# Constant matmuls in the tensor engine's waits around a second layer's front, and a table fill moved to another queue

## The chip, the cores and the metric

The kernel runs on one core of a Trainium2 chip. Its engines each run a program of their own and meet in semaphores: TensorE (PE) multiplies, VectorE (DVE), ScalarE (ACT) and GpSimd (POOL) do elementwise work, SyncE (SP) mostly issues transfers; ACT and POOL issue some too. The metric is the device time of one execution in microseconds (us); of several runs the median counts. A second, profiled execution gives a trace. PE's clock has two levels, 1.2 and 2.4 GHz; the trace reports the granted level as a share of the higher one.

## What is computed

Two layers over x of 2048 tokens by 128, each x + s(xn) * silu(f(xn)) with xn the layer-normalized x.

```python
x = L0_attn_x; xn = _layernorm(x)
s = _L0_attn_ref(xn, W)                    # linear attention: elu+1 of q and k, one KV matrix
g = _silu(_L0_ffn_ref(xn, gate, w0, w1, wo))  # 64 experts, each token goes to its best 2
x = x + s * g; xn = _layernorm(x)          # second layer
s = _L1_attn_ref(xn, ...)                  # 16 heads of 8: compressed blocks, 2 selected blocks, window of 32
g = _silu(_L1_ffn_ref(xn, ...))            # tanh of three dense matrices
x = x + s * g
```

## The kernel before

Tokens stand in 16 tiles of 128, four to a group (NG = 4 groups of GW = 512). All instructions stand in the order in which they are written, engine by engine; nothing reorders them but PE's own pairing of weight loads and multiplications. All matmuls that the change touches or adds are float32, and each shows in the trace as two instructions.

*First layer, choice of experts.* SP loads x in four parts. Per group DVE sums up statistics, POOL takes the inverse root, DVE (`inverse`) and ACT (`norm`) normalize two tiles each, PE turns them (`turn_tokens`), ACT copies, PE makes the gate's logits (`logits`), DVE picks two experts for each token and writes one-hot rows (`choose`), PE counts ranks from them (`ranks`), and DVE computes the row of the scratch table `xs_rows` that each token goes to (`place`, which ends at L889). POOL then scatters: 32 indirect transfers, eight a group (L437). The table must first be filled with zero rows and an index that lies outside; that is one transfer of 3,640 KB from the zero rows `zrows` (L337), and POOL waits for it (`xs_init`). `qkv` needs W0, which SP loads ahead of the fill. Behind it SP loads the rest of the constants, the expert weights of the first 16 experts and the second layer's small weights.

*Experts.* When all rows are scattered, SP loads them four experts at a time, PE runs through 64 experts, ACT and DVE gate between two products, and POOL scatters results to `yt_rows` (L464).

*Second layer's front.* SP loads the two results of each token back in four parts (`yg`, semaphores `yg_in`). DVE adds them, except for the last group, which PE adds in PSUM (bank 6, two matmuls of 512 columns). Gating, residual and statistics follow, then `turn_tokens` and `projections` alternate: eight of these, each with two matmuls of 512 columns; DVE `rotate`s each (L1021), POOL adds (L534) and multiplies (L539). Then dense part, values, the choice of two blocks on DVE (`imp_mm` to `pos_set`) and the masks (L1072, L1074; `selm_set`).

*Scores.* A loop over s of 64 steps of 32 queries: PE `scores(s)`, ACT copies, DVE maxima (L1142), POOL subtracts (L554), ACT exponentials, DVE turns the probabilities (L1150), PE `values` from s = 8 (PV_AT) on. In steps 2 to 6 PE also makes one block of compressed values a step, and in step 3 the last group's values and gates. Scores alternate between PSUM banks 0-1 and 2-3; values use 4 and 5.

## Time and profile before

| | us |
|---|---|
| median of three runs | 384.82 |
| lowest, highest run | 378.11, 386.53 |
| profiled execution, its own time | 375.57 |
| its span, first to last instruction | 373.7 |
| PE busy (share of the span) | 290.3 (78%) |
| DVE busy | 250.9 (67%) |
| POOL busy | 259.1 (69%) |
| ACT busy | 204.1 (55%) |

Shares of the whole span say little here, as each stretch has its own limit. The chain that ended last, followed back from the last instruction, gives PE 30%, POOL 23%, DVE 15%, DMA 10%. The time of the profiled execution is 1.87 us more than its span.

### The profile page before, as it was taken

How to read it: one execution, taken by the hardware profiler on the slowest of the kernel's cores; microseconds unless marked ns; L12 is line 12 of the kernel's file. 1: busy time of each engine (PE TensorE's matmuls, PEld its weight loads, DVE VectorE, ACT ScalarE, POOL GpSimd, SP SyncE). 2: the span in 40 equal slices, each digit the busy share in tenths (PEclk: the TensorE clock that was granted, in tenths of full speed). 3: DMA queues.
4: the chain of work that ended last, by engine and by line, in shares of the span. 5: the costliest groups of instructions: out<-in, count | busy, mean ns of one | idle time of the engine just before them, and what ended most of it. 6: DMA issues, size and time to landing. Idle time of an engine off the chain costs nothing.

```text
span 373.7 us, 12654 instructions
## 1 busy us (share of the span) xinstructions
PE 290.3 (78%) x4683; PEld 247.0 (66%) x4683; DVE 250.9 (67%) x730; ACT 204.1 (55%) x446; POOL 259.1 (69%) x403
## 2 busy tenths in 40 slices
PE   1778496899999999960599799687977978877570
PEld 0655375899999999960245688566766856665560
DVE  6885633333333333412988968999999999999951
ACT  2513536254444545431238867778876987887400
POOL 4277778666656566676679366799988988899720
PEclk9999989699999999995579969989897998999695
DMA  8999772269999999517100125600000000000000
GB/s 263 371 356 361 182 276 80 58 195 273 288 315 326 314 339 325 151 26 195 39 0 0 9 22 41 47 4 20 11 11 11 11 10 11 11 11 11 11 11 21
DMA packets 82331, 46.86 MB, mean 125 GB/s; under 512 B 38638, under 2 KB 80149, under 8 KB 82017
## 3 DMA queue, kind: packets, MB, share of 16 engines
q1 hardware_dynamic: 78912, 41.75, 40.0%
q0 software_dynamic: 3072, 4.25, 3.6%
q8 instruction: 36, 0.59, 0.6%
q14 instruction: 23, 0.18, 0.2%
q10 hardware_dynamic: 288, 0.10, 0.1%
HBM read 36.01 MB, written 10.58 MB: 125 GB/s over the span
## 4 chain that ended last, share of the span: by engine, by line
PE 30%; POOL 23%; DVE 15%; issue 15%; DMA 10%; SPq 2%; ACT 1%; POOLq 1%; DVEq 0%; ACTq 0%
PE psum L1225 28%; POOL rope L554 10%; DVE arena L1142 7%; POOL xs_rows L437 6%; DMA xs_rows<-arena 4%; DVE arena L1150 3%; POOL yt_rows L464 3%; DMA arena<-xs_rows 2%; DMA yt_rows<-arena 2%; POOL arena L554 2%; PE psum L1343 2%; DMA arena<-yt_rows 1%; POOL arena L568 1%; POOL arena L571 1%; SPq L403 1%
## 5 line engine op out<-in xcount | busy, mean ns | idle before, releaser
L1225 PE MATMUL psum<-arena 128*32 128x36 f32 (+9 forms) x3978 | 219.3, 250 | 22.6 <-DVE arena L1150 11.0
L1225 PEld LDWEIGHTS psum<-arena 128*32 128x32 f32 (+3 forms) x3978 | 195.9, 149 | 40.8 <-issue 17.5
L554 POOL TENSOR_TENSOR rope<-rope,arena 128x64 f32<-128x64 f32 x156 | 82.0, 556 | 13.1 <-DVE arena L1142 11.7
L464 POOL DMA_INDIRECT yt_rows<-arena x64 | 60.3, 942 | 37.0 <-issue 20.1
L948 DVE TENSOR_TENSOR arena<-arena,psum 128x224 f32<-128x224 f32 x64 | 24.9, 389 | 59.7 <-ACT arena L679 54.9
L1142 DVE TENSOR_REDUCE arena<-rope 128x4 f32<-128x64 f32 x156 | 47.4, 357 | 3.4 <-ACT rope L782 3.4
L679 ACT ACTIVATE arena<-psum 128x224 f32<-128x224 f32 x64 | 22.9, 357 | 48.2 <-PE psum L1225 45.3
L782 ACT ACTIVATE rope<-psum 128x512 f32<-128x512 f32 (+4 forms) x52 | 36.4, 701 | 20.7 <-DVE arena L1150 12.6
L437 POOL DMA_INDIRECT xs_rows<-arena x32 | 32.5, 1015 | 17.0 <-issue 9.1
L1150 DVE STREAM_TRANSPOSE arena<-rope 128x512 f32<-128x512 f32 (+4 forms) x52 | 43.2, 831 | 0.0
L788 ACT ACTIVATE rope<-rope 128x512 f32<-128x512 f32 (+4 forms) x52 | 38.0, 731 | 5.3 <-POOL rope L554 4.8
L687 ACT ACTIVATE arena<-psum,arena 112x128 f32<-112x128 f32 x64 | 23.5, 367 | 5.1 <-PE psum L1225 0.4
L1225 PE MATMUL psum<-arena,bfc 128*128 128x64 bf16 (+1 forms) x280 | 18.6, 198 | 7.7 <-DVE arena L869 3.5
L755 ACT ACTIVATE arena<-arena,cst 128x128 f32<-128x128 f32 x64 | 23.5, 397 | 0.0
L1225 PEld LDWEIGHTS psum<-arena,bfc 128*128 128x128 bf16 (+1 forms) x280 | 12.4, 101 | 14.3 <-issue 7.4
L554 POOL TENSOR_TENSOR arena<-arena 128x64 f32<-128x64 f32 (+5 forms) x36 | 18.8, 551 | 4.3 <-DVE arena L1142 4.0
L1225 PE MATMUL psum<-arena,cst 128*128 128x128 f32 (+2 forms) x38 | 9.6, 392 | 14.9 <-DMA arena<-yt_rows 14.9
L1225 PEld LDWEIGHTS psum<-arena,cst 128*128 128x128 f32 (+1 forms) x38 | 5.8, 218 | 16.9 <-DMA arena<-yt_rows 15.1
L1225 PE MATMUL psum<-arena,wsm 128*128 128x512 f32 x32 | 16.4, 658 | 0.7 <-ACT arena L724 0.7
L1225 PE MATMUL psum<-mask,bfc 64*128 64x192 bf16 x128 | 16.2, 248 | 0.0
L1523 PE MATMUL psum<-cst,arena 128*128 128x128 f32 x16 | 5.0, 312 | 13.7 <-DVE arena L1190 11.9
L1235 PE MATMUL psum<-cst,arena 128*128 128x128 f32 x32 | 7.7, 388 | 10.0 <-ACT arena L604 10.0
(164 smaller groups left out, 379.1 us busy)
## 6 DMA issues: line engine op xcount, KB each, us to landing
arena<-in_L_ffn_w_dram SPq DMA_DIRECT2D x64, 256.0 KB, 4.5
arena<-in_L_ffn_wo_dram SPq DMA_DIRECT2D x32, 256.0 KB, 5.4
xs_rows<-arena SPq DMA_DIRECT2D x1, 3640.0 KB, 14.5
arena<-xs_rows SPq DMA_DIRECT2D x16, 227.5 KB, 4.8
rope<-in_c_rope_dram SPq DMA_DIRECT2D x1, 2048.0 KB, 9.2
arena<-yt_rows SPq DMA_DIRECT2D x8, 256.0 KB, 4.5
x<-in_L_attn_x_dram SPq DMA_DIRECT2D x4, 256.0 KB, 4.3
yt_rows<-arena POOLq DMA_INDIRECT x64
```

Source lines behind the costliest of these rows:

```text
L437: pool.indirect_dma_start(xs[:, :], bass.IndirectOffsetOnAxis(ap=desti[:, k, t:t + 1], axis=0), xr[:, t, k, :], None, bounds_check=E * CAP ...
L464: pool.indirect_dma_start(yt[:, :], bass.IndirectOffsetOnAxis(ap=xg.bitcast(I32)[0:CAP, b, u % QB, D:D + 1], axis=0), ysb[0:CAP, u, :], No ...
L554: pool.tensor_tensor(sl[:, :, lo:hi], sl[:, :, lo:hi], mx[:, s % SR, b, :].unsqueeze(2).to_broadcast([P, HG, hi - lo]), ALU.subtract).then ...
L679: act.activation(sg[:, v % 2, :, :], psum[:, 2 + v % 4, 0:2 * CAP].rearrange("p (a c) -> p a c", a=2), ACT.Silu).then_inc(silu_set, 1)
L687: act.activation(ysb[0:CAP, u, :], psum[0:CAP, 6 + u % 2, 0:D], ACT.Copy, scale=xg[0:CAP, b, u % QB, D + 1:D + 2]).then_inc(y_cp, 1)
L755: act.activation(q4[:, i % 2, :, a, :], q2[:, i * P:(i + 1) * P].rearrange("p (s q) -> p s q", s=SPT), ACT.Copy, scale=q4m[:, a:a + 1]).th ...
L782: act.activation(sc[s % SR][:, 0:HG * w].rearrange("p (h c) -> p h c", h=HG), scores_at(s)[:, :, 0:w], ACT.Copy).then_inc(sc_cp, 1)
L788: act.activation(sc[s % SR][:, 0:HG * w], sc[s % SR][:, 0:HG * w], ACT.Exp, scale=SCALE).then_inc(p_set, 1)
L948: dve.tensor_tensor(inter[:, v % 4, :, :], sg[:, v % 2, :, :], psum[:, 2 + v % 4, 2 * CAP:4 * CAP].rearrange("p (a c) -> p a c", a=2), ALU ...
L1142: dve.tensor_reduce(mx[:, s % SR, b, :], sl[:, :, lo:hi], AX, ALU.max).then_inc(mx_set, 1)
L1150: dve.transpose(pt[:, s % TR, 0:nb, :], sc[s % SR][:, 0:nb * 32].rearrange("p (a b) -> p a b", b=32)).then_inc(pt_set, 1)
L1225: return pe.matmul(out, lhsT, rhs, start=start, stop=stop, skip_group_check=True)
```

## The change

Four things are changed. The fill of `xs_rows` goes from SP's queue to ACT's, behind the identity matrix, the gate's weights and ACT's first table load; SP waits for the fill to land before it issues W0 and all that follows, and loads a part of the constants behind x's first part instead of its last. DVE places group 0 before the last group's `inverse`. PE gets matmuls of constants whose results nobody reads: 20 of a zero row at its start, into PSUM bank 6, and, by a new function `keep_warm(bank, n)`, products of the identity with itself: 4 after the second group's logits, 6 once the first part of `yg` is in, 5 and 3 after the last group's sum, 4 after the choice of blocks, and one or two after each of the scores 0 to 7.

```diff
         for g in range(NG):
             sp.dma_start(x[:, g * G:(g + 1) * G, :], x_v[...]).then_inc(x_in_s[g], 16)
-        sp.dma_start(cst[:, P:C_QP], c_f32[:, P:C_QP]).then_inc(cst_in, 16)
+            if g == 0:
+                sp.dma_start(cst[:, P:C_QP], c_f32[:, P:C_QP]).then_inc(cst_in, 16)
+        sp.wait_ge(xs_init, 16)
         sp.dma_start(wqkv[:, 0:3 * D], W0).then_inc(w0_in, 16)
-        sp.wait_ge(zrows_set, 2)
-        sp.dma_start(xs..., zrows...).then_inc(xs_init, 16)
         sp.dma_start(cst[:, C_QP:], c_f32[:, C_QP:]).then_inc(cst2_in, 16)
...
         act.activation(warm[:, :], zrow[:, 0:1], ACT.Exp).then_inc(act_c, 1)
+        act.wait_ge(zrows_set, 2)
+        act.dma_start(xs..., zrows...).then_inc(xs_init, 16)
...
         choose(0)
+        place(0)
         inverse(NG - 1, rstd_set, inv_set, xnv_set, rows1)
-        place(0)
...
+        def keep_warm(bank, n):
+            for _ in range(n):
+                mm(psum[:, bank, 0:P], ident, ident)
...
+        pe.wait_ge(zrow_set, 1)
+        for _ in range(20):
+            mm(psum[:, 6, 0:P], zrow[:, 0:P], zrow[:, 0:P])
         turn_tokens(0, ...)
         logits(0)
         turn_tokens(1, ...)
         logits(1)
+        keep_warm(6, 4)
...
+        pe.wait_ge(yg_in[0], 32)
+        keep_warm(5, 6)
         pe.wait_ge(yg_in[NG - 1], 32)
         mm(last, ident, yg[:, NT - G:, 0, :], stop=False)
         mm(last, ident, yg[:, NT - G:, 1, :], start=False).then_inc(ysum_mm, 1)
         pe.wait_ge(rot_set, 4)
+        keep_warm(5, 5)
+        pe.wait_ge(rstd2_set, 1)
+        keep_warm(5, 3)
...
         mm(psum[:, 0, 0:SELN + 1], ...).then_inc(pos_mm, 1)
+        pe.wait_ge(f_set, 2)
+        keep_warm(7, 4)
...
             if s < NSUB:
                 scores(s)
+            if s < PV_AT:
+                keep_warm(7 if s == 0 else 4, 2 if s < 2 else 1)
```

PE's own order at the start of the program; the turns are the rows with `cst,arena`, the logits those 64 wide, the ranks those with `bfc`. Before:

```order
L1235 MATMUL psum<-cst,arena 128x128 x4
L1225 MATMUL psum<-arena 128x64 x4
L1235 MATMUL psum<-cst,arena 128x128 x4
L1225 MATMUL psum<-arena 128x64 x4
L1225 MATMUL psum<-arena,bfc 128x64 x10
```

And after the change:

```order
L1227 MATMUL psum<-arena 128x128 x20
L1242 MATMUL psum<-cst,arena 128x128 x4
L1227 MATMUL psum<-arena 128x64 x4
L1242 MATMUL psum<-cst,arena 128x128 x4
L1227 MATMUL psum<-arena 128x64 x4
L1227 MATMUL psum<-cst 128x128 x4
L1227 MATMUL psum<-arena,bfc 128x64 x10
```

Twenty matmuls now stand ahead of the first turn, and four between the second group's logits and the first group's ranks.

PE's order from the last group's sum (`arena,cst`) to the first projections (`wsm`), with the semaphores that each waits for. Before:

```order
L1225 MATMUL psum<-arena,cst 128x512 [waits yg_in3]
L1225 MATMUL psum<-arena,cst 128x512
L1235 MATMUL psum<-cst,arena 128x128 [waits xn2_set,xnv2_set,ident_in,rot_set]
L1235 MATMUL psum<-cst,arena 128x128 x3
L1225 MATMUL psum<-arena,wsm 128x512 [waits xt2_cp]
```

And after the change:

```order
L1227 MATMUL psum<-cst 128x128 [waits yg_in0]
L1227 MATMUL psum<-cst 128x128 x5
L1227 MATMUL psum<-arena,cst 128x512 [waits yg_in3]
L1227 MATMUL psum<-arena,cst 128x512
L1227 MATMUL psum<-cst 128x128 [waits rot_set]
L1227 MATMUL psum<-cst 128x128 x4
L1227 MATMUL psum<-cst 128x128 [waits rstd2_set]
L1227 MATMUL psum<-cst 128x128 x2
L1242 MATMUL psum<-cst,arena 128x128 [waits xnv2_set,xn2_set,ident_in]
L1242 MATMUL psum<-cst,arena 128x128 x3
L1227 MATMUL psum<-arena,wsm 128x512 [waits xt2_cp]
```

Six constants stand ahead of the sum and eight between it and the turns of the first group.

PE's order from score 1 to the first block of compressed values (`pew,wvr`). Before:

```order
L1225 MATMUL psum<-arena 128x2x64 x2
L1225 MATMUL psum<-arena,bfc 128x2x16 x2
L1225 MATMUL psum<-mask,bfc 128x2x96 x2
L1225 MATMUL psum<-arena 128x2x32 x2
L1225 MATMUL psum<-arena 128x2x64 x2
L1225 MATMUL psum<-pew,wvr 128x128
```

And after the change:

```order
L1227 MATMUL psum<-arena 128x2x64 x2
L1227 MATMUL psum<-cst 128x128 x2
L1227 MATMUL psum<-arena,bfc 128x2x16 x2
L1227 MATMUL psum<-mask,bfc 128x2x96 x2
L1227 MATMUL psum<-arena 128x2x32 x2
L1227 MATMUL psum<-arena 128x2x64 x2
L1227 MATMUL psum<-cst 128x128
L1227 MATMUL psum<-pew,wvr 128x128
```

Two constants come between scores 1 and 2, and one between score 2 and the compressed values.

## Rows read from the trace of the kernel before

**Rows 1.** the chain that ended last in order of time: start, duration (us), what

```profile
3.95 14.51 DMA xs_rows<-arena
...
60.37 2.30 DMA xs_rows<-arena
```

**Rows 2.** timeline of the start, all engines: start, us, engine, line, operation [idle before <-releaser]

```profile
1.15 0.10 POOL L430 MEMSET arena<- 128x1 int32 x1
...
8.14 1.09 PE L1235 MATMUL psum<-cst,arena 128*128 128x128 f32 x4 [8.14 <-ACT arena L604]
...
11.99 0.63 DVE L856 MAX8 arena<-psum 128x8 f32<-128x64 f32 x4 [0.77 <-PE psum L1225]
...
13.58 1.94 PE L1225 MATMUL psum<-arena 128*128 128x64 f32 x8 [0.78 <-ACT arena L609]
...
14.86 0.60 DVE L840 TENSOR_SCALAR arena<-x,mv,sd 128x128 f32<-128x128 f32 x2
...
15.32 0.74 PE L1225 MATMUL psum<-arena,bfc 128*128 128x64 bf16 x10
...
18.01 0.17 DVE L889 SCALAR_TENSOR_TENSOR arena<-arena 128x8 int32<-128x8 f32 x1
...
19.44 1.25 POOL L437 DMA_INDIRECT xs_rows<-arena  x1 [7.60 <-DMA xs_rows<-arena]
```

**Rows 3.** timeline of the second layer's front, all engines

```profile
174.53 0.69 DVE L995 TENSOR_TENSOR arena<-arena 128x512 f32<-128x512 f32 x1 [10.29 <-DMA arena<-yt_rows]
...
179.93 3.78 PE L1225 MATMUL psum<-arena,cst 128*128 128x512 f32 x4 [14.86 <-DMA arena<-yt_rows]
...
185.56 1.09 PE L1235 MATMUL psum<-cst,arena 128*128 128x128 f32 x4 [1.84 <-ACT arena L604]
...
187.33 3.78 PE L1225 MATMUL psum<-arena,wsm 128*128 128x512 f32 x4 [0.69 <-ACT arena L724]
...
189.93 0.22 DVE L1041 CAST bfc<-cst 128x128 bf16<-128x128 f32 x1
...
191.15 1.29 DVE L1021 SCALAR_TENSOR_TENSOR arena<-psum,rope 128x512 f32<-128x512 f32 x2 [1.00 <-PE psum L1225]
...
195.26 0.60 PE L1235 MATMUL psum<-cst,arena 128*128 128x128 f32 x4
...
195.70 3.60 PE L1225 MATMUL psum<-arena,wsm 128*128 128x512 f32 x8
```

**Rows 4.** stretches: busy us of each engine, then PEclk, DMA share, GB/s

```profile
10.00:15.00 5.00, 4.21 (x19) 3.85 (x19) 4.16 (x29) 2.63 (x8) 1.56 (x3) 1.00 1.04 415
191.00:192.00 1.00, 1.00 (x6) 1.00 (x5) 0.85 (x2) 0.00 (x0) 0.04 (x1) 0.56 0.00 0
192.50:206.00 13.50, 13.50 (x47) 6.97 (x46) 11.14 (x25) 10.20 (x20) 12.74 (x10) 1.00 0.00 0
215.00:216.00 1.00, 0.89 (x18) 0.90 (x20) 1.00 (x6) 1.00 (x3) 0.00 (x0) 0.89 0.36 25
222.00:223.00 1.00, 1.00 (x6) 0.65 (x5) 1.00 (x4) 0.00 (x0) 1.00 (x3) 0.70 0.46 32
```

**Rows 5.** timeline of PE around the first scores

```profile
213.72 0.19 PE L1225 MATMUL psum<-arena,bfc 64*128 64x32 bf16 x2 [1.34 <-DVE arena L1074]
...
217.64 1.22 PE L1225 MATMUL psum<-arena,cst 128*128 128x128 f32 x4
...
220.43 2.11 PE L1225 MATMUL psum<-wvg,arena 128*128 128x131 f32 x8
...
222.94 1.16 PE L1225 MATMUL psum<-arena,cst 128*128 128x128 f32 x8
224.03 0.19 PE L1225 MATMUL psum<-arena,bfc 64*128 64x32 bf16 x2
```

**Rows 6.** DMA issues of the page: KB of each, us to landing

```profile
xs_rows<-arena SPq DMA_DIRECT2D x1, 3640.0 KB, 14.5
```

**Rows 7.** timeline of DVE around the first scores

```profile
221.90 0.66 DVE L1074 TENSOR_SCALAR arena<-arena 128x960 bf16<-128x960 f32 x1
```

More of the change, by code:

```diff
@@ L332, in _ @@
                 sp.dma_start(x[:, g * G:(g + 1) * G, :], x_v[:, g * G:(g + 1) * G, :]).then_inc(x_in_s[g], 16)
-            sp.dma_start(cst[:, P:C_QP], c_f32[:, P:C_QP]).then_inc(cst_in, 16)
+                if g == 0:
+                    sp.dma_start(cst[:, P:C_QP], c_f32[:, P:C_QP]).then_inc(cst_in, 16)
+            sp.wait_ge(xs_init, 16)
             sp.dma_start(wqkv[:, 0:3 * D], W0).then_inc(w0_in, 16)
-            sp.wait_ge(zrows_set, 2)
-            sp.dma_start(xs.rearrange("(p a n) r -> p a (n r)", p=P, n=ZR),
-                         zrows.rearrange("p n r -> p (n r)").unsqueeze(1).to_broadcast([P, E * CAP // (P * ZR), ZR * ROW])
-                         ).then_inc(xs_init, 16)
             sp.dma_start(cst[:, C_QP:], c_f32[:, C_QP:]).then_inc(cst2_in, 16)
@@ L598, in _ @@
             act.activation(warm[:, :], zrow[:, 0:1], ACT.Exp).then_inc(act_c, 1)
+            act.wait_ge(zrows_set, 2)
+            act.dma_start(xs.rearrange("(p a n) r -> p a (n r)", p=P, n=ZR),
+                          zrows.rearrange("p n r -> p (n r)").unsqueeze(1).to_broadcast([P, E * CAP // (P * ZR), ZR * ROW])
+                          ).then_inc(xs_init, 16)
             def norm(g, sem_inv, sem_xn, rows):
```

## The prediction

> **What bounds the kernel now.** I read the chain of work that ended last in order of time first, then the timelines of the three places that the change touches, then the granted clock in stretches. Three places matter.
>
> The start: the fill of the scratch table takes 14.51 us from its issue at 3.95, and the 32 scatters behind it end the stretch, with the last one landing at 62.67 [rows 1]. The first scatter begins at 19.44 after 7.60 us of idle that the fill ended; but the DVE row that sets the first destinations ends at 18.18, only 0.28 before the fill lands at 18.46 [rows 1, 2]. So two things are due almost together. The reader is to see there that an earlier fill alone is worth 0.28 us.
>
> The second layer's front: PE works from 179.93 to 183.71, idles, turns the first tokens in 1.09, and spends 3.78 on the first projection pair; the later pairs take 3.60 for two, and the later turns 0.60 [rows 3]. The granted clock explains it: 0.56 of full in 191 to 192, so it rises from 1.2 to 2.4 GHz at about 191.9 [rows 4]. From 187.33 PE had worked almost without a break: 4.6 us before the rise.
>
> The first scores: in 215 to 216 the mean is 0.89, so the clock falls at about 215.8, and with 0.70 in 222 to 223 it comes back at 222.6 [rows 4]. Low, PE worked on for 6.8 us here before it came back. Just ahead of the fall PE had idled 1.34 us before the first score [rows 5].
>
> At the start the stretches report a clock of 1.00 [rows 4], but four turns take 1.09 at 8.14, as at 185.56 and not as at 195.26 [rows 2, 3]. I take the durations: PE is at 1.2 GHz there.
>
> **The price of one constant matmul.** Before has none. The nearest rows are 128x131 and 128x128 f32 matmuls, each of which shows as two instructions: at 1.2 GHz eight instructions in 2.11, 0.53 us for one matmul (the short group's 1.22 for four gives 0.61); at 2.4 GHz eight in 1.16, 0.29 [rows 5]. I take 0.53 and 0.29.
>
> **The start, part by part.** The fill moves from SP's queue, behind x, a part of the constants and W0, to ACT's, which reaches it after its table load; the later loads wait on SP until it has landed. It waits there for DVE's zero rows, as it did on SP; behind it on ACT stands the first normalization, for x that DVE has not yet summed up, so nothing is held. Its 3,640 KB [rows 6] and x's 1,024 KB at the 415 GB/s of 10 to 15 [rows 4] take 11.5 us; from 3.95, where it started before, it lands near 15.4. Bounds: 18.46 if nothing changes, 15.4 by this rate. Either way the destinations, at 18.18, come last, so what the earlier landing brings alone stays at 0.28. What is held on SP (W0, the rest of the constants, eight sets of expert weights, the small loads, the rope table) is wanted by the first qkv on PE and by the experts, which can't start before the scatters land; an estimate at the same rate puts W0 before 19 and the expert weights (24 loads of 256 KB) before 35, with more than 25 us to spare before 62.67. I cost the hold at nothing; without that cover each microsecond of lateness would count. The constants moved ahead of x's last three parts delay those by one issue; DVE reaches them with x already there, and I cost that at nothing too.
>
> Twenty matmuls of zeros begin when the zero row stands at 1.25 [rows 2] and take between 5.8 (all at 0.29) and 10.6 us (all at 0.53). The first turns were due at 8.14. If the clock rises 4.6 us after 1.25, they end at 1.25 + 4.6 + (20 - 8.7) x 0.29 = 9.1, one microsecond late; but the turns then save 0.49 and the logits part of their 1.94, so DVE's MAX8, which had idled 0.77 for them, starts between 0.77 early and on time. Placing group 0 ahead of the last inverse takes the latter's two normalizations, 0.60 us, from before it [rows 2], but placing also needs the ranks, which PE made from 15.32 to 16.06. Four more constants now stand between logits 1 and those ranks: 1.2 us at the high clock, which lie in the wait for DVE's one-hot rows, or 2.1 at the low one, which don't. Gain at best, with the clock up throughout: 0.77 + 0.60 = 1.37. If the clock is lost again after logits 0, logits 1 end some 0.9 earlier than the 15.52 of before (0.49 from the turns, the rest from logits 0), and the ranks come at 14.6 + 2.1 + 0.74 = 17.5, 1.4 late, of which the 0.28 is free: 1.1 lost. At worst, at 1.2 GHz all along, 15.52 + 2.1 + 0.74 = 18.4, 2.3 late, 2.0 lost. PE has only short work between the twenty and the four, so I trust neither state; I take +0.2, near the middle of 1.37 and -1.1, and keep both outer ends for the range.
>
> The Trainium skill's page "TensorE: Matmul & The Clock Gate" (Part 4: PE-mode transpose) says that a transposing matmul does not count as PE being busy for the gate. No row of this kernel separates that. By it, little but the logits would hold the clock between the twenty and the four; it speaks for the lost state and a sum 1.3 us smaller.
>
> **The front.** Six constants wait for the first part of yg, which DVE had at 174.53; at 0.53 they end at 177.7, inside the wait for the last part, which ends at 179.93 [rows 3]: nothing. Behind the two matmuls that end at 183.71 stand five and three more; their waits (rotated weights, first inverse root) are met by then. Queued behind them on PE are the turns of group 0, due at 185.56, and everything waits for those. If the clock rises 4.6 us after 179.93, at 184.5, 1.5 are done at 0.53 and 6.5 at 0.29: the end is 186.4, the turns start 0.85 late. They and the next turns save 0.49 each (1.09 to 0.60), the first projection pair 3.78 - 1.80 = 1.98: net 2.1. Rise by 183.7: 8 x 0.29 = 2.3, end 186.0, net 2.5. Rise at 186.7 (6.8 us): end 187.4, net 1.1. What is late next: DVE is busy until 190.15 with the cast at L1041 and took the first rotation at 191.15, so it follows by 1.0 at once; POOL's adds are busy 12.74 of the 13.5 us from 192.5 [rows 3, 4], so they give 0.76 more. I let 1.8 through.
>
> **The first scores.** Four constants after the second-choice count lie in the 1.34 idle (4 x 0.29 = 1.2), two after the first score in a wait for DVE: nothing at the high clock. From then on they are in PE's stream: two, one, one before the fourth score, then four. Without the fall, the stretch from 215.8 to 222.6 shrinks, but score 4 waits for the mask that DVE ends at 222.56, against its start at 224.03: at most 1.47 earlier [rows 5, 7]. The four later constants then cost 4 x 0.29 = 1.16 between score and compressed value, where PE runs without gaps (222.94 + 1.16 meets 224.03). Net +0.3; at best +1.47 if DVE covers them too, at worst, with the clock down anyway, 4 x 0.53 + 1.16 = 3.3 lost.
>
> **Sum.** 0.2 + 1.8 + 0.3 = 2.3 us. The profiled execution took 375.57 (span 373.7, and 1.87 around it), so it would take 373.3. It is 9.25 below the median of the three runs, 384.82, and below their lowest, 378.11. The middle of all four times is 381.5. I start from 383.2, halfway between that and the median, and get 380.9, say 381.0. About 2% (7.7 us, 377.1 to 392.5) is what a measurement of this kernel can tell from no change.
>
> **Rivals.**
> *The clock does not come in time.* If the front's rise stays at 191.9, the eight constants take 4.24 us and hold the first turns until 187.95: 2.4 lost. With the four at the start (1.1) and the four in the scores (1.16) that is 4.7, 387.9: slower than before. It decides from the point where the eight end later than 185.56 by more than the 2.96 that they bring, with the rise after about 189. For it: PE's 3.78 us from 179.93 did not raise the clock before. Against: now no gap follows them.
> *Everything pays.* 1.37 + 2.5 + 1.47 = 5.3: 377.9. For it: DVE's waits are all for PE at those places. Against: POOL's 0.76 of slack.
> *The spread is what is bought.* The runs differ by 8.4 us from each other. If a usual execution loses its 9.25 over the profiled one in these three waits, by falls that the constants prevent, the result is the profiled time less 2.3, 373.3. For it: the low stretches in [rows 4] depend on small gaps. Against: the loop behind 240 is untouched, and has most of the time.
> *It does not do what it says.* The fill could land no sooner and the constants stay hidden at an unchanged clock: 383.2. That lies in the forecast's range.
>
> **Chances.** Forecast 0.56, with its own range 377 to 386; clock not in time 0.13; everything pays 0.17; spread 0.14. The range reaches from under the spread's 373.3 to the late clock's 387.9: 372 to 388. Faster by over 2%: 0.14 and half of the 0.17, which ends so near 377.1, 0.23; slower by over 2%: only a late clock on top of the start's and the scores' worst ends, 0.04; within: 0.73.
>
> **What would show it.** In the profile after: the first scatter between 18 and 20 (right if within 0.5 of 19.2); a clock of 1.00 before the first turns of the front, those in 0.60 and the first pair in 1.8; no fall between 213 and 222, score 4 by about 222.7 after its own front; the loop behind as before. Wrong if the front's first turns come over 1 us later at 1.2 GHz, if expert weights end a wait of PE, or if the runs settle near 373.

## The result

The changed kernel is slower. Its median is 380.38 us (378.26 to 383.52, 7 runs) beside 380.40 of the kernel before. Some executions of either kernel are some per cent longer at a lower clock, so that every ratio in this text leaves them out, and a kernel whose profiled execution was such a slow one is read at its start alone. The ratio of the changed kernel to the kernel before is 1.0091, with a 95% interval of 1.0053 to 1.0129: 3.4 us lost, where the sum of the prediction was 2.3 us gained. Measured a second time it was 1.0077 (1.0043 to 1.0112). All ratios below are to the kernel before. The profiled execution took 378.64 us (span 376.8), 3.1 more than that of before.

**The start.** The chain that ended last, in order of time (start, duration, what), begins with another transfer than before [rows 1]:

```profile
2.79 12.98 DMA x<-in_L_attn_x_dram
```

The timeline of the changed kernel's start, all engines (start, us, engine, line, operation, idle before and what ended it), beside [rows 2]:

```profile
2.94 0.65 ACTq L598 DMA_DIRECT2D xs_rows<-arena  x1
...
7.49 0.87 DVE L830 BATCH_NORM_STATS2 stats<-x 128x6 f32<-128x128 f32 x4
...
7.88 0.63 PE L1242 MATMUL psum<-cst,arena 128*128 128x128 f32 x4 [0.28 <-ACT arena L606]
...
11.59 1.94 PE L1227 MATMUL psum<-arena 128*128 128x64 f32 x8 [0.78 <-ACT arena L611]
...
13.32 2.02 PE L1227 MATMUL psum<-cst 128*128 128x128 f32 x8
...
15.79 0.87 DVE L830 BATCH_NORM_STATS2 stats<-x 128x6 f32<-128x128 f32 x4 [6.59 <-DMA x<-in_L_attn_x_dram]
16.33 0.34 SPq L337 DMA_DIRECT2D arena<-in_L_attn_W_dram  x1
...
17.70 0.55 DVE L858 MAX8 arena<-psum 128x8 f32<-128x64 f32 x4
...
20.65 0.69 PE L1227 MATMUL psum<-arena,bfc 128*128 128x64 bf16 x10 [5.31 <-DVE arena L871]
...
23.30 0.17 DVE L891 SCALAR_TENSOR_TENSOR arena<-arena 128x8 int32<-128x8 f32 x1
...
24.61 1.23 POOL L435 DMA_INDIRECT xs_rows<-arena  x1 [6.08 <-issue]
```

The fill goes out a microsecond earlier, at 2.94, and has landed when SP's first held load is issued at 16.33. But DVE, which works through the four parts of x in order, waits 6.59 us for the last one and gets it at 15.79. The choice of experts stands behind that on DVE: MAX8 starts at 17.70 instead of 11.99, the destinations are set at 23.30 instead of 18.01, and the first scatter is at 24.61 instead of 19.44 [rows 2]. The 5.17 us come out of a transfer that the change only issues 0.46 later (2.79 instead of 2.33), but beside which another now runs. Most of the 5.17 reaches the end of the stretch: the last scatter lands at 67.25 instead of 62.67 [rows 1], 4.58 later.

```profile
64.96 2.29 DMA xs_rows<-arena
```

The page's issue row shows that the fill's own time went down by 1.1 us [rows 6]:

```profile
xs_rows<-arena ACTq DMA_DIRECT2D x1, 3640.0 KB, 13.4
```

**The front**, from the timeline of all engines [rows 3], and the granted clock (the number after POOL's) in two stretches [rows 4]:

```profile
177.43 0.69 DVE L997 TENSOR_TENSOR arena<-arena 128x512 f32<-128x512 f32 x1 [9.87 <-DMA arena<-yt_rows]
...
183.04 3.78 PE L1227 MATMUL psum<-arena,cst 128*128 128x512 f32 x4 [2.66 <-DMA arena<-yt_rows]
186.61 3.07 PE L1227 MATMUL psum<-cst 128*128 128x128 f32 x16
...
189.52 0.60 PE L1242 MATMUL psum<-cst,arena 128*128 128x128 f32 x4
...
190.81 1.99 PE L1227 MATMUL psum<-arena,wsm 128*128 128x512 f32 x4 [0.69 <-ACT arena L726]
...
193.62 1.28 DVE L1023 SCALAR_TENSOR_TENSOR arena<-psum,rope 128x512 f32<-128x512 f32 x2
```

```profile
188.00:190.00 2.00, 2.00 (x15) 1.88 (x14) 1.97 (x10) 0.83 (x2) 2.00 (x2) 0.76 0.00 0
...
191.00:192.00 1.00, 1.00 (x3) 0.48 (x3) 0.97 (x3) 0.62 (x2) 1.00 (x1) 1.00 0.00 0
```

Counted from PE's own sums (179.93 before, 183.04 now) the first turns come 0.85 later, as forecast, and take 0.60 instead of 1.09. A mean of 0.76 in 188 to 190 puts the clock's rise at 189.0, inside the last constants. The first projection pair takes 1.99 instead of 3.78, and the first rotation, 11.22 behind PE's sums before, is 10.58 behind them now.

**The scores.** PE's timeline [rows 5] and the clock [rows 4]:

```profile
223.91 0.19 PE L1227 MATMUL psum<-arena,bfc 64*128 64x32 bf16 x2
...
226.82 0.19 PE L1227 MATMUL psum<-arena,bfc 64*128 64x32 bf16 x2
...
227.50 0.49 PE L1227 MATMUL psum<-cst 128*128 128x128 f32 x2
227.92 0.48 PE L1227 MATMUL psum<-pew,wvr 16*128 16x128 f32 x2
...
229.43 0.19 PE L1227 MATMUL psum<-arena,bfc 64*128 64x32 bf16 x2
```

```profile
215.00:216.00 1.00, 1.00 (x15) 0.88 (x16) 1.00 (x3) 1.00 (x1) 0.00 (x0) 1.00 0.45 31
...
222.00:223.00 1.00, 1.00 (x8) 0.76 (x7) 1.00 (x1) 0.65 (x2) 1.00 (x2) 1.00 0.42 34
```

The clock no longer falls, and the fourth score is at 223.91, level with the 224.03 of before although the front is behind. From there a single constant holds PE for 0.42 (227.50 to 227.92), and the steps are 2.91 and 2.61 long, where both were 2.19 before.

**The end.** The last output, which no row ahead of the prediction shows, is longer too. PE's last stretch of value multiplications, in the kernel before:

```profile
356.44 2.38 PE L1225 MATMUL psum<-arena 128*32 128x36 f32 x124 [0.21 <-issue]
360.18 1.51 PE L1225 MATMUL psum<-arena 128*32 128x36 f32 x68 [1.35 <-issue]
```

and in the changed one:

```profile
359.69 2.46 PE L1227 MATMUL psum<-arena 128*32 128x72 f32 x124 [1.65 <-DVE arena L1152]
363.82 1.01 PE L1227 MATMUL psum<-arena 128*32 128x36 f32 x44 [1.67 <-issue]
```

PE stops between pieces of 124 multiplications with their weight loads. Three of the four stops are put down to nothing that the program waits for; at the one of 1.65 the row names DVE, but its transpose ended at 358.81, 0.88 before PE went on. What all four have in common is a load of 16 KB on an instruction queue (q8 of the page) that ends 1.0 to 1.2 us before PE goes on: in the changed kernel these loads end at 358.59 and 362.70, and PE goes on at 359.69 and 363.82. The way from the fifteenth reciprocal of the outputs to the end of the last addition is 10.62 us instead of 8.66 (358.74 to 369.36, and 357.11 to 365.77). Of these 1.96, 1.50 lie ahead of the sixteenth reciprocal, at the stops, and 0.46 behind it: the clock is 0.72 of full in 366 to 367 and 0.50 from there, and the last two projections take 0.80 and 0.79 instead of 0.49.

### The profile page after: what moved, and what is told of

It reads as the page before. It is cut to its first block, busy times and chain, and to the rows that moved or that the text cites. A ratio compares the mean times of both kernels' runs of the same rounds, so it can differ in the third digit from the quotient of the medians.

```text
span 376.8 us, 12861 instructions
## 1 busy us (share of the span) xinstructions
PE 300.4 (80%) x4787; PEld 257.1 (68%) x4787; DVE 251.1 (67%) x730; ACT 204.5 (54%) x446; POOL 259.1 (69%) x403
## 3 DMA queue, kind: packets, MB, share of 16 engines
HBM read 36.01 MB, written 10.58 MB: 124 GB/s over the span
## 4 chain that ended last, share of the span: by engine, by line
PE 28%; DVE 23%; POOL 17%; issue 14%; DMA 10%; ACT 5%; SPq 2%; POOLq 1%; DVEq 0%; ACTq 0%
PE psum L1227 25%; DVE arena L1144 10%; POOL rope L552 8%; POOL yt_rows L462 5%; DVE arena L1152 5%; DMA x<-in_L_attn_x_dram 3%; DMA arena<-xs_rows 2%; DMA yt_rows<-arena 2%; POOL arena L552 2%; DMA arena<-yt_rows 1%; PE psum L1354 1%; SPq L401 1%; POOL arena L566 1%; DVE arena L1162 1%; POOL arena L569 1%
## 5 line engine op out<-in xcount | busy, mean ns | idle before, releaser
L1227 PE MATMUL psum<-arena 128*32 128x36 f32 (+11 forms) x4018 | 222.2, 248 | 28.6 <-DVE arena L1152 12.7
L1227 PEld LDWEIGHTS psum<-arena 128*32 128x32 f32 (+4 forms) x4018 | 198.3, 147 | 47.2 <-issue 20.9
L1227 PE MATMUL psum<-cst 128*128 128x128 f32 x64 | 13.5, 364 | 9.1 <-DMA arena<-yt_rows 9.1
L1227 PEld LDWEIGHTS psum<-cst 128*128 128x128 f32 x64 | 11.5, 260 | 11.3 <-DMA arena<-yt_rows 9.3
L606 ACT ACTIVATE arena<-x,sd 128x128 f32<-128x128 f32 x16 | 7.0, 485 | 18.0 <-DVE sd L839 18.0
L1541 PE MATMUL psum<-cst,arena 128*128 128x128 f32 x16 | 5.1, 319 | 12.8 <-DVE arena L1192 12.4
L1227 PE MATMUL psum<-arena,wsm 128*128 128x512 f32 x32 | 14.5, 595 | 0.7 <-ACT arena L726 0.7
```

Of the source, the lines that this page charges most:

```text
L1227: return pe.matmul(out, lhsT, rhs, start=start, stop=stop, skip_group_check=True)
```

## The experiments

Two theories stood against each other: the loss is the last part of x, starved by the fill on the other queue; or it is the constants, which hold PE and change its clock.

**The fill back on the old queue, all else as changed.** All constants, and the first placing's move, stay.

```diff
-                if g == 0:
-                    sp.dma_start(cst[:, P:C_QP], c_f32[:, P:C_QP]).then_inc(cst_in, 16)
-            sp.wait_ge(xs_init, 16)
+            sp.dma_start(cst[:, P:C_QP], c_f32[:, P:C_QP]).then_inc(cst_in, 16)
             sp.dma_start(wqkv[:, 0:3 * D], W0).then_inc(w0_in, 16)
+            sp.wait_ge(zrows_set, 2)
+            sp.dma_start(xs.rearrange("(p a n) r -> p a (n r)", p=P, n=ZR),
...
-            act.wait_ge(zrows_set, 2)
-            act.dma_start(xs.rearrange("(p a n) r -> p a (n r)", p=P, n=ZR),
...
```

> Theory 1: the loss comes from the last part of x, which the fill on the other queue holds back (15.77 in the changed kernel), and DVE, which stands in order, waits 6.59 us for it with the first placing behind. With the fill and all loads back in the old order on SP, and all constants and the moved placing kept, x's last part is there by about 9, the first scatter begins between 18 and 19.7 instead of 24.61, and some 5 us come back: ratio to the kernel before 0.990 to 0.998. Theory 2: the constants on PE cost the time (they stand ahead of turns, ranks and scores); then the ratio stays near the 1.009 of the changed kernel.

Ratio 0.9976 (0.9935 to 1.0016). In the timeline of its start DVE has the last x without a wait, and the first scatter is where it was before. The row names ACT, but the fill lands at 18.4, as it did before:

```profile
9.16 0.87 DVE L828 BATCH_NORM_STATS2 stats<-x 128x6 f32<-128x128 f32 x4
...
19.45 1.23 POOL L437 DMA_INDIRECT xs_rows<-arena  x1 [7.63 <-ACT arena L616]
```

Run once more, side by side with the changed kernel:

> The changed kernel, once more, beside the next three. Theory (x's last part is starved by the fill): x's last part at 14.7 to 15.8, first scatter 24 to 25, ratio 1.005 to 1.012. Rival (the first measurement was the chip's): ratio as of the kernel with the fill on the old queue.

> The changed kernel with the fill and the loads behind it back on the old queue, once more, on the same chip. Theory: first scatter 19.5, ratio to before 0.994 to 1.000, and 0.8 to 1.4% under the changed kernel of the same call. Rival (the queue isn't what costs): within 0.4% of the changed kernel.

1.0077 (1.0043 to 1.0112) for the changed kernel and 0.9967 (0.9927 to 1.0006) with the old queue, 1.1% apart on one chip. In this execution of the changed kernel x's last part came at 13.90 and the first scatter at 22.71: earlier than expected, but late again.

**The queue alone**: the lines above the other way round, on the kernel before, without a constant and with the old placing.

> The kernel before with nothing but the fill on ACT's queue, the constants behind x's first part and SP's wait for the fill; no constant matmuls, placing in the old order. Theory 1: first scatter between 24 and 25.5, 4 to 6 us lost, ratio 1.011 to 1.016. Theory 2: ratio within 0.997 to 1.003.

1.0122 (1.0024 to 1.0219), from four runs: the queue alone loses about what the whole change loses. The fastest of the four took 381.37 us, the slowest that it is compared with 379.31. In its start x's last part is late again, and the first scatter is at 23.83, a little earlier than expected:

```profile
14.71 0.87 DVE L830 BATCH_NORM_STATS2 stats<-x 128x6 f32<-128x128 f32 x4 [5.80 <-DMA x<-in_L_attn_x_dram]
```

**The fill on the new queue, but only behind x:**

```diff
             act.wait_ge(zrows_set, 2)
+            for g in range(NG):
+                act.wait_ge(x_in_s[g], 16)
             act.dma_start(xs.rearrange("(p a n) r -> p a (n r)", p=P, n=ZR),
...
```

> The changed kernel, except that ACT waits for all four parts of x before it issues the fill. Theory 1: x is in by about 7, the fill lands between 15 and 18, the first scatter begins between 17.5 and 19.5; ratio 0.988 to 0.998. Theory 2: ratio near 1.009, as the constants are all there. A third case: the wait holds ACT's first normalization or the fill lands late, after 19; then the first scatter comes after 20.

1.0020 (0.9981 to 1.0058). The timeline shows what the wait costs and what it saves:

```profile
7.16 0.64 ACTq L600 DMA_DIRECT2D xs_rows<-arena  x1
...
20.17 1.23 POOL L435 DMA_INDIRECT xs_rows<-arena  x1 [8.66 <-issue]
```

All four parts of x are there by 7.16, when the fill goes out, and the scatters start 4.4 us earlier than in the changed kernel, with the fill 4.2 later. The constants on SP stand between x's parts here too, so their place is not what delays x. This is close to the third case of the expectation: ACT's first normalization is held to 7.85, the fill lands near 18.8, the destinations stand at 19.03, and the first scatter is 0.7 later than on the old queue. The queue as such does x no harm; running beside it does.

**The fill in pieces of half the size.** The changed kernel cuts the fill into rows of 7,280 bytes; here they are of 3,640, twice as many. On ACT's queue, in the changed kernel's page, the fill is 528 of 816 packets, 288 being there before:

```profile
q10 hardware_dynamic: 816, 3.83, 2.5%
```

```diff
-            act.dma_start(xs.rearrange("(p a n) r -> p a (n r)", p=P, n=ZR),
-                          zrows.rearrange("p n r -> p (n r)").unsqueeze(1).to_broadcast([P, E * CAP // (P * ZR), ZR * ROW])
+            act.dma_start(xs.rearrange("(p a n) r -> p a (n r)", p=P, n=ZR // 2),
+                          zrows[:, 0:ZR // 2, :].rearrange("p n r -> p (n r)").unsqueeze(1).to_broadcast([P, E * CAP // (P * ZR // 2), ZR // 2 * ROW])
```

> The changed kernel with the same fill cut into pieces of half the size (3,640 bytes instead of 7,280, twice as many). If the two queues take turns piece by piece, x's last part (512 rows of 512 bytes against 512 pieces of the fill) lands when half of the fill is through, near 9 to 10 instead of 15.77, and the first scatter near 18.5 to 20: ratio 0.990 to 1.000. If x's last part simply waits for the fill, or they share by bytes, it still lands after 13 and the ratio stays near 1.009.

1.0006 (0.9963 to 1.0049), just above what was expected, and x's last part comes halfway through the fill, which lands at 17.4:

```profile
9.96 0.87 DVE L830 BATCH_NORM_STATS2 stats<-x 128x6 f32<-128x128 f32 x4 [0.97 <-DMA x<-in_L_attn_x_dram]
...
18.54 1.23 POOL L435 DMA_INDIRECT xs_rows<-arena  x1 [5.83 <-issue]
```

So the size of the pieces counts, with the same bytes. The trace also counts the pieces that each queue moves. In the changed kernel all but some 190 of x's 2,048 pieces, 512 bytes each, have passed by 7 us. From 7 to 9 it counts 110 pieces of the fill and 77 of SP's queue; from 13 to 15 it counts 118 and 8, and ACT's queue then has all the time of the 16 transfer engines (100.8%). So it is not the whole part that is slow: it waits for the last pieces of a few engines. In those last 2 us each engine moves about 7 pieces of the fill, and 8 pieces of SP's queue beside them fit one engine that takes a piece of each queue in turn.

An estimate from these numbers: a piece of the fill holds an engine for 0.27 us (16 engines x 2 us / 118), half a piece for 0.14 (215 of them from 7 to 9), and one of x for 0.03. The first pieces of the fill run at 6 us. An engine that then still has its whole share of x's last part to move, 512 / 16 = 32 pieces, ends at 6 + 32 x 0.30 = 15.6, and with half pieces at 6 + 32 x 0.17 = 11.4. The last part came at 15.77, 14.68 and 13.87 in three executions with whole pieces, and at 9.94 here and 11.75 in a later kernel with half ones; the earlier ones would be those in which the slowest engine had less left. The trace doesn't tell the engines apart, so the turns are argued from the counts and not seen. The Trainium skill's page "DMA: Bandwidth & Descriptors" (Queues, rings and completion order) says that each transfer engine goes round the queues that have work and changes only where a packet ends; the runs agree with it in kind.

**Each other part alone**, on the kernel before (with `keep_warm` as in the change). The first placing's move:

```diff
+            place(0)
             inverse(NG - 1, rstd_set, inv_set, xnv_set, rows1)
-            place(0)
```

> The kernel before with the first group's placing ahead of the fourth group's normalization, and nothing else. Theory (it brings the first scatter forward by the normalization, 0.5 to 0.6, and delays the third group's turn on ScalarE by about 4, which VectorE, busy throughout, doesn't wait for): first scatter at 18.9, ratio 0.997 to 1.001. Rival (the later normalization holds up the third group's logits, TensorE waits over 3 us for them, and this is what the changed kernel lost): third and fourth groups' scatters later than before, ratio 1.004 or more.

1.0012 (0.9971 to 1.0052), first scatter at 19.43: behind the fill, which still lands at the old time, the move brings nothing and loses nothing. The start's twenty and four:

```diff
+            pe.wait_ge(zrow_set, 1)
+            for _ in range(20):
+                mm(psum[:, 6, 0:P], zrow[:, 0:P], zrow[:, 0:P])
             turn_tokens(0, xn_set, xnv_set, xt_mm, xt_cp, rows1)
...
             logits(1)
+            keep_warm(6, 4)
```

> The kernel before with the twenty multiplications of zeros and the four constants at the start alone; fill and placing as before. Theory (they sit in a wait and change only when TensorE's clock rises and falls): x's last part without a wait, first scatter at 19.4, the first turns 0.60 instead of 1.09, the first addition of the second layer at 173.1 to 174.5, ratio 0.996 to 1.000. If 24 instructions at the very start move the cuts of TensorE's code, the last combine comes 6.0 after the fifteenth instead of 4.6, and the ratio is up to 1.004. Rival (they spend granted clock that is missed in the layer behind): first addition of the second layer later than 175.5, ratio 1.003 or more.

1.0016 (0.9982 to 1.0051): nothing that can be told. The first scatter is at 19.52, behind the fill. The front's fourteen:

```diff
             last = psum[:, 3 + NG - 1, :]
+            pe.wait_ge(yg_in[0], 32)
+            keep_warm(5, 6)
...
             pe.wait_ge(rot_set, 4)
+            keep_warm(5, 5)
+            pe.wait_ge(rstd2_set, 1)
+            keep_warm(5, 3)
```

> The kernel before with the fourteen constants of the front alone (six, five and three); queue, fill, start and scores as before. Theory (the stages of the front add up as read in the changed kernel): first scatter at 19.4 as before, the first addition of the second layer at 174.5 give or take 1.5, the second layer's turns at 0.60 each, the stretch from that addition to the row of the key columns (L1068 of before) 32.9 instead of 34.6, and 1.7 to 2.1 us less in all: ratio 0.994 to 0.996. If the end of the program is set by where TensorE's code is cut into blocks (14 more instructions with their weight loads move the cuts), the last combine comes 6.0 after the fifteenth instead of 4.6, and the ratio is 0.998 to 1.000. Rival (the constants buy nothing in the time, as the ratio of the kernel with the fill on the old queue suggests): the stretch is as before and the ratio 1.000.

0.9943 (0.9888 to 0.9997): the one part that gains. Its first addition of the second layer came at 178.71, far from the expected 174.5, out of a stage that the edit doesn't touch. The stretch from the first addition of the second layer to the key columns' row is 33.14 us (before 34.56, changed 32.90), and the scores behind it keep the clock without a constant of their own: in the changed kernel's stretch from 212 to 240 the clock is 1.00, and it is here too. The scores' fourteen:

```diff
+            pe.wait_ge(f_set, 2)
+            keep_warm(7, 4)
...
+                if s < PV_AT:
+                    keep_warm(7 if s == 0 else 4, 2 if s < 2 else 1)
```

> The kernel before with the constants of the scores alone (four ahead of them, then two, two and six single ones). Theory (each single one at scores 4 to 7 stands in TensorE's stream and costs 0.42, the clock that no longer falls gives back about 1.4 by score 4): from the key columns' row to the first combine 32.2 to 32.4 instead of 31.9, ratio 1.001, and 1.004 to 1.005 if the end also loses 1.4. Rival (the sum as it was predicted, 0.29 a constant): 31.6, ratio 0.999.

1.0002 (0.9970 to 1.0034). From the key columns' row to the first combine (the reciprocal that begins a token tile's output) it is 32.25 us, against 31.89 before and 32.26 in the changed kernel: the loss of 0.4 that the stages gave.

**All constants but the four after scores 4 to 7**, with the fill on the old queue:

```diff
-                if s < PV_AT:
+                if s < 4:
                     keep_warm(7 if s == 0 else 4, 2 if s < 2 else 1)
```

> The kernel with the fill back on the old queue and all constants but those after scores 4 to 7. Theory (these four cost 0.42 each on the path): the first combine 1.6 to 1.7 earlier against the key columns' row than with them (30.7 instead of 32.3), no fall of the clock between scores 0 and 4, and a ratio of 0.992 to 0.994 to the kernel before, against 0.998 with them. Rival (VectorE's masking sets the combine, the four are hidden): 32.3 and 0.998 as with them; or the clock falls after score 4 without them and takes back what they cost.

0.9939 (0.9905 to 0.9974): the best of all, and faster than both kernels. The same stretch is 31.43 instead of 32.35 with the four: 0.9 of the expected 1.6 reaches the combine. From score 4 to score 8 it takes 7.43 instead of 8.78, so the four cost 1.35 there. The step behind score 4 is 2.91 long with its constant and without; PE waits for DVE in it, as in the kernel with the front's constants alone, which has no constant behind any score:

```profile
226.99 0.48 PE L1225 MATMUL psum<-pew,wvr 16*128 16x128 f32 x2 [0.65 <-DVE arena L1119]
```

The stretch to the first combine is 31.41 with the front's constants alone, so the first ten of the scores buy nothing that the front's had not bought in that execution.

**What lengthens the end.** Work of no weight, 32 or 64 narrow multiplications of zeros ahead of PE's first turns, only to move what comes behind:

```diff
+            pe.wait_ge(zrow_set, 1)
+            for _ in range(32):
+                pe.matmul(psum[:, 6, 0:2], zrow[:, 0:P], zrow[:, 0:2], start=True, stop=True, skip_group_check=True)
```

> The kernel before with 32 multiplications of zeros, two columns wide each, at the start and nothing else: work of no weight that lengthens TensorE's code by 64 pairs of load and multiplication. Theory (TensorE's code comes in pieces of 16 KB, and in the last output TensorE waits for a piece wherever a cut falls; before, the last cut leaves 68 pairs of the values' multiplications to do): with 64 more pairs a second cut falls in the last output, a few pairs ahead of its end, and from the fifteenth combine to the end of the last addition it takes 9.5 to 10.6 us instead of 8.66. Rival (the constants in the layer change TensorE's clock, and that makes the end longer): 8.5 to 8.8.

> The same with 64 such multiplications, 128 pairs, which is 256 instructions and one piece. Theory of the cuts: they fall where they fell before, 60 to 70 pairs ahead of the end, and the end takes 8.5 to 8.9 us, as without any. Rival (more code is longer to load, wherever the cuts fall): longer than with 32, above 9.5.

Both hold up the start (13.81 and 27.46 us of zeros), so only the end is read. PE's timeline with 32:

```profile
368.30 2.54 PE L1225 MATMUL psum<-arena 128*32 128x36 f32 x124 [1.37 <-issue]
372.37 0.29 PE L1225 MATMUL psum<-arena 128*32 128x36 f32 x6 [1.53 <-issue]
```

and with 64:

```profile
377.60 2.38 PE L1225 MATMUL psum<-arena 128*32 128x36 f32 x124 [0.58 <-issue]
381.31 1.51 PE L1225 MATMUL psum<-arena 128*32 128x36 f32 x68 [1.34 <-issue]
```

The end takes 10.49 us with 32 (366.57 to 377.06) and 8.83 with 64 (378.08 to 386.91), 8.66 with none. With 64 the last cut leaves 68 multiplications again, the number of before; with 32 it leaves six. The other kernels fit: each added constant is two pairs more and moves the cuts by two, and the last cut leaves 78 with five constants, 94 and 95 with fourteen, 36 with 48 and 44 with 52. So code comes in pieces, and where the last cuts fall goes by the code added, starting over after 128 pairs. Here too each stop in the rows ends 1.0 to 1.2 us after a load on the instruction queue. In the whole program of the kernel before that queue shows 36 loads of 0.59 MB, 16 KB each, and 37 in the changed kernel; PE's 9,366 and 9,574 instructions make 36.6 and 37.4 pieces of 256. The Trainium skill's page "Advanced Engine Details and Errata" (ISA Cache) gives 16 KB and 256 instructions for a line: 64 zeros are 128 weight loads and 128 multiplications, one line, and the cuts fall where they fell.

The price of a cut is less sure than its place. With no constant the end took 8.66 and 9.16 (the placing's), with fourteen 9.48 (front) and 9.58 (scores). With all 52, and the same 44 left, it took 10.62 and, run again, 10.40 in the changed kernel, 10.63 with the fill on the old queue, 10.31 with half pieces, but 9.65 with the fill behind x. So about a microsecond is scatter.

**Fewer and wider constants in the front.** The same columns in five matmuls of 256 or 384, on the kernel before:

```diff
             last = psum[:, 3 + NG - 1, :]
+            pe.wait_ge(yg_in[0], 32)
+            pe.wait_ge(cst_in, 16)
+            for _ in range(2):
+                mm(psum[:, 5, 0:3 * P], ident, cst[:, 0:3 * P])
...
             pe.wait_ge(rot_set, 4)
+            mm(psum[:, 5, 0:3 * P], ident, cst[:, 0:3 * P])
+            mm(psum[:, 5, 0:2 * P], ident, cst[:, 0:2 * P])
+            pe.wait_ge(rstd2_set, 1)
+            mm(psum[:, 5, 0:3 * P], ident, cst[:, 0:3 * P])
```

> The kernel before with the front's constants alone, the same columns in five multiplications of 256 or 384 columns instead of fourteen of 128. Theory (the front gains about 1.5, the scores another 0.5 since the clock doesn't fall there, and fewer instructions move the cuts of the code less): turns of the second layer 0.60, from the first addition to the key columns 33, from there to the first combine 31.4, the end 8.7 to 9.2 instead of 9.48 with fourteen; ratio 0.992 to 0.995. Rival (what the fourteen bought is within the scatter): ratio 0.998 to 1.002.

Only two of its runs could be compared (376.23 and 377.19 us), too few for a ratio, so it ran again:

> The kernel before with the front's constants alone in five wide multiplications. Theory: as the fourteen narrow ones gave (0.994) or a little better by the end that is shorter: 0.991 to 0.996. Rival: 0.998 to 1.002.

0.9972 (0.9922 to 1.0023): no better than fourteen, and not told from nothing. The first turns take 0.63, but two hopes of the expectation failed: the end was 9.73 us, no shorter, and the clock fell in the scores again (0.88 over 212 to 240), which it had not with fourteen. With the fill in half pieces on ACT's queue:

> The changed kernel with the fill in pieces of half the size, the front's constants in five wide multiplications, and no constants at the start or the scores. Theory: x's last part is there by 10 and the first scatter by 18.5 to 19.5, the rest as with the wide front on the old queue; ratio 0.990 to 0.995. Rival (what the fill's earlier landing gives is lost again where the weights land later): the same ratio as with the wide front on the old queue, or up to 0.002 above it.

1.0103 (1.0054 to 1.0151), a miss. DVE had x's last part at 11.78, and the first scatter was at 20.58: 1.1 us late, a third of the 1.0%. Where the rest went is open, and its size unsure: the runs compared fall into three of 377.5 to 378.4 us and four of 381.1 to 383.1. Half the size is half a cure at best.

## Why the prediction was wrong

The forecast time, 381.0, stood near the 380.38 measured, but by its starting point: 383.2 was set halfway between the median of three runs and the middle of all four times, and the kernel before has a median of 378.5 over the 35 runs beside the last experiments. So it is luck. What the text forecast was a gain of 2.3 us; what happened was a loss of about 3.4.

*The step that failed* is in the start: "The constants moved ahead of x's last three parts delay those by one issue; DVE reaches them with x already there, and I cost that at nothing too", and with it that the fill's move "alone stays at 0.28". The rate of 415 GB/s was used to find out when the fill lands, 15.4 (about 16.3 it was), but never for what runs beside it. On SP the fill stood behind x, and none of those executions has x's last part late; on ACT's queue it overlaps x, and x's last part lasted 12.98 us. None of the rivals had this: three kept to PE's clock and the spread, and the fourth had the fill land no sooner. Five executions show DVE waiting for x beside the fill, until 15.79, 14.71 and 13.90 with whole pieces, 11.78 and 9.96 with half ones, and none does for x's last part where the fill is behind x, by the queue or by a wait. A slip besides: "Either way the destinations, at 18.18, come last" does not hold with the fill at 18.46.

*The start's constants* went the way of the lost clock: high through the second turns (0.63, 1.08 for the first logits, 0.61), low for the second logits (1.94) and for the four (2.02, as priced). The rule of the Trainium skill's page "TensorE: Matmul & The Clock Gate" (Part 4: PE-mode transpose) that a transposing matmul, which the turns are, does not count as PE being busy in the same way, which spoke for this way, fits; but PE also idled 0.78 us ahead of each logits, so the rows don't separate the two. Both states are real: with the fill on the old queue one execution kept the clock (1.08 for the second logits, 1.11 for the four) and had the destinations at 16.64, 1.54 earlier than before, and the next lost it (1.94 and 2.02) and had them at 18.41. In both the first scatter then waited for the fill. In the changed kernel all of it hid in the wait for x; alone it measured 1.0016, so the +0.2 can't be told from nothing.

*The hold* cost nothing that a row shows: the held loads start at 16.33, and from 24 to 180 us no wait of PE, ACT or DVE is put down to one of them.

*The front* went as worked out. The turns came 0.85 late, with the clock up before them; from PE's sums to the key columns' row (209.09 before, 210.33 now) the stretch is 27.29 us instead of 29.16, 1.87 gained against the 1.8 let through. Two sizes in it were off and cancelled: against PE's sums the clock rose 1.4 later than forecast (189.0 against 183.04, 184.5 against 179.93), and a constant among others cost 0.43 at 1.2 GHz, two instructions at 0.21, not 0.53. The rival *The clock does not come in time* did not happen here, and its condition could not: eight constants at 0.53 end 2.39 late, never over 2.96. The times give this part 0.6%, 2.1 us, with an interval that ends near nothing, and 0.3% for its wide form, which can't be told from nothing. Single executions without a constant also had their first turns at 0.63 (the placing's kernel), so it buys a chance of a clock that sometimes comes anyway.

*The scores* failed too, in a wait and in a size. Score 4 came 1.36 earlier against the key columns' row (13.58 instead of 14.94; forecast at most 1.47). But the steps from score 4 to score 8 took 2.07 longer (8.78 instead of 6.71): score 8 is 0.7 late, and the first combine 0.4, for a forecast of +0.3. Of the 2.07, 0.72 are the step behind score 4, which is 2.91 long instead of 2.19 with and without a constant in it: an earlier score 4 runs into a wait for DVE, and the sum had counted the whole 1.47 as won. The other three steps grew by 0.42, 0.42 and 0.51, 1.35 for four constants that were costed at 4 x 0.29 = 1.16; the one behind score 4 was free, in that wait. The price of 0.29 was read off a group in which one matmul starts under another's end.

*The end* was called untouched with the loop. The loop is: from the first to the fifteenth combine 116.13 us before and 116.15 now. The last output behind it took 1.96 more. The cuts of PE's code moved, and kernels with the same cuts took 1.0 to 2.0 more than before.

Between the two profiled executions the stages add up to the 3.1 us: the last scatter 4.58 later, the expert stage behind it 1.68 shorter, the front 1.66 shorter from the first addition to the key columns' row, 0.37 lost to the first combine, 0.02 in the loop, 1.96 in the last output, and 0.49 gained behind it. The change doesn't touch the expert stage, which scatters. The first addition of the second layer came 2.90 later (177.43), but the kernels that are the same as before up to that point had it at 174.53, 175.72, 177.52 and 178.71; from the last scatter's landing it took 111.9, 113.1, 115.2 and 115.1 us there, and 110.2 in the changed kernel. Why was not tried. Over many runs the queue is worth about 1.1%, and everything else together about -0.3%, with intervals that reach 1 (0.9976 and 0.9967 with the fill on the old queue).

## What to carry to other kernels

A transfer moved to another queue no longer stands behind what it stood behind: list what it will now overlap, and ask whose pieces are small, since a load in small rows beside a fill in large ones may end only with the fill. Multiplying constants in a wait can bring the clock up in time, but only inside the wait: one in the stream costs its full time each step, and the instructions themselves shift where code is loaded, which shows where PE sets the end.

## What the runs showed of the hardware

- A load of 256 KB in rows of 512 bytes lasted 12.98, 11.89 and 11.08 us beside a fill of 3,640 KB in rows of 7,280 bytes on another queue, and 7.14 and 8.95 beside the same fill in rows of 3,640. Its last few pieces are what is late.
- PE stops for 0.2 to 1.7 us at cuts 124 pairs of load and multiplication apart, and goes on 1.0 to 1.2 us after a load of 16 KB on an instruction queue has ended (nine stops in four executions); adding 256 instructions put the cuts back in place, adding half of that made the last output 1.8 us longer in one execution.
- Two columns cost as much as 128: 32 narrow multiplications of zeros more took 13.65 us more (27.46 and 13.81), 0.21 for each of their 64 instructions, and the front's constants, 128 columns each, start 0.21 apart at 1.2 GHz. The turns behind the narrow zeros took 1.09, so the clock was low there too.
